# Moving three copies to VectorE, pairing two transposes of x, storing a row in one transfer, and reordering the last unit in a fused attention and FFN kernel

## The chip, the cores and the metric

The kernel runs on one core of a Trainium2 chip. The metric is the time of one execution on the device, in microseconds; the figure for a kernel is the median of its runs.

## What is computed

The input x has the shape (8, 512, 256): eight rows of 512 tokens with 256 channels. Both branches see the same layer-normalised x, and their results are added to x.

```python
xn = _layernorm(x, axis=-1)
x = x + attention(xn, Wq, Wk, Wv, Wo) + ffn(xn, SU_ug, SU_dp, Wscale_ug, Wscale_dp, W_up, W_gate, W_down)

# attention: 32 query heads, 8 key/value heads, head size 64, rotary embedding
scores = einsum('bgrtd,bgsd->bgrts', qg, k) / 8
allowed = (j <= i) & (i - j < 128)            # a sliding window of 128 keys
out = softmax(where(allowed, scores, -inf)) @ v
return out @ Wo

# ffn: Walsh-Hadamard transforms around a gated FFN, 256 -> 1024 -> 256
x = fwht(x * SU_ug) / 64
x = silu(x @ W_gate.T * s_gate) * (x @ W_up.T * s_up)
return fwht(x * SU_dp) / 64 @ W_down.T * s_down
```

## The kernel before, in words

Every projection is done with operands split in a high and a low fp32r part and three matmuls for each product. The transforms are folded into the weights once, at the start.

For each row b the work on TensorE (PE) has two stages. The first is the FFN: `hidden` (gate and up), `down`, and some projections of queries between them, and at its end `values(0)` and `values(1)`. The second is attention, written as a loop over `UNITS` = 17 units. Tile n is key/value head n // 4 with query block n % 4, four heads in one tile, so a row has 32 tiles; unit u works on the scores of tiles 2u and 2u+1, on the transposes of tiles 2u-2 and 2u-1, and on the product with the values of that pair. The text calls the place n = 2u or 2u+1 a slot.

Between these, PE does the fillers of each slot, which `fillers(b, n)` lists: projections of q and k, the value tiles 2 and 3 at slots 1 and 3 (`values`), the output projections (`project_out`, called wo), and at slots 22 and 24 the transposes of the next row's normalised x (`transposed_x`, part 0 and part 1). All of these results go to PROJ, which has two PSUM banks taken in turn, in the order of the list `USES`. `place` gives a use its bank; `bank` makes PE wait until the use before last, which had the same bank, has been read:

```python
def bank(*what):
    u = TURN[what]
    if u >= 2:
        pe.wait_ge(*has_read(u - 2))
    return PROJ[:, u % 2, :]
```

For x the reader is `x_low` on VectorE (DVE), which runs after `x_high` on ScalarE (ACT). `x_low(b + 1, 0)` stands in unit 11 and `x_low(b + 1, 1)` in unit 12, each between the two calls of `fold` of its unit.

The softmax of a tile passes from engine to engine: `scores` (PE) -> `fold` (DVE: mask, then the maximum) -> `exps` (ACT) -> `inverse_sum` (DVE) -> `normalise` (GpSimd, called POOL) -> `transposes` (PE, into the single PSUM buffer TR) -> `t_copy` (ACT, out of TR) -> `mask` (POOL) -> `values_mixed` (PE, into O and a half of TR) -> `o_copy` (ACT) -> `o_low` (DVE) -> `project_out`. The transposes of a tile wait for `t_copy` of the tile before; those of an even tile wait also for `tr_read`, the first of the two instructions of `o_low`.

`values_mixed` needs, beside v, two helpers: `v_step` (differences of neighbouring value tiles, by `value_step` on POOL) and `v_mix` (half of one tile and half of its neighbour). v_mix is made by `value_mix` on ACT: two copies of 64 partitions by 512, three times a row, once ahead of the units and after the exponentials of units 0 and 1.

The queue of SyncE (SP) issues nearly all transfers in an order written out by hand. At the end of a row it stores `acc` to `out` in two halves, each after the wo that completes it. POOL takes the next row's x into `acc` once both halves have landed.

Of the kernel before, what the change touches and what calls it, by code (L numbers as in the profile page):

```python
# [5 lines left out]
def attention_and_ffn_block(  # L6
# [82 lines left out]
    def fillers(b, n):  # L89

        found = []
        if n in (X_SLOT, X_SLOT + 2) and b + 1 < BATCH:
            found.append(("x", b + 1, 0, (n - X_SLOT) // 2))
        if n in (1, 3):
            found.append(("v", b, 0, 2 + n // 2))
        for part in range(2):
            found += [(kind, row, m, part) for kind, m, row in rope_jobs(b, n, part)]
        if n in WO_SLOTS:
            found.append(("wo", b, *WO_SLOTS[n]))
        return found  # L100
# [36 lines left out]
    with ctx:  # L137
# [167 lines left out]
        def wait_apart(eng, name, semaphore, value):  # L305

            eng.wait_ge(semaphore, value)
            eng.sem_inc(waited[name], 1)
# [6 lines left out]
        def _(sp):  # L315
# [60 lines left out]
            for b in range(BATCH):  # L376
# [69 lines left out]
                for part in range(2):  # L446
                    tiles_of_part = slice(2 * part, 2 * part + 2)
                    wait_apart(sp, "sp", wo_added, (b + 1) * 2 * NKV + 2 * NKV - 1 + part)
                    sp.dma_start(out[b, :, :].rearrange("(t p) c -> p t c", p=P)[:, tiles_of_part, :],
                                 acc[:, tiles_of_part, :]).then_inc(out_stored, 16)  # L450

            sp.wait_ge(out_stored, 16 * (2 * BATCH + 1))

        @block.gpsimd
        def _(pool):
# [48 lines left out]
            for b in range(BATCH):  # L504
# [27 lines left out]
                wait_apart(pool, "pool", out_stored, 2 * b * 16 + 16)  # L532
# [20 lines left out]
        def _(act):  # L553
# [60 lines left out]
            for b in range(BATCH):  # L614
# [5 lines left out]
                def value_mix(i):  # L620

                    act.wait_ge(v_done, b * TT + i + 1)
                    HP = P // 2
                    nc.scalar.activation(v_mix[0:HP, i - 1, :], v_sb[0:HP, i, :], ACT.Copy)
                    nc.scalar.activation(v_mix[HP:P, i - 1, :], v_sb[HP:P, i - 1, :], ACT.Copy).then_inc(v_mixed, 1)

# [57 lines left out]
                value_mix(1)  # L684
# [6 lines left out]
                for u in range(UNITS):  # L691
# [7 lines left out]
                    for c in range(CT):  # L699
                        if 2 * u == X_SLOT + 2 * c and b + 1 < BATCH:  # L700
                            x_high(b + 1, c)
# [10 lines left out]
                    if not u:  # L712
                        value_mix(2)
                    if u:
                        o_copy(u - 1)
                    if u == 1:
                        value_mix(3)

        @block.vector
        def _(dve):  # L720
# [126 lines left out]
            for b in range(BATCH):  # L847
# [65 lines left out]

                for u in range(UNITS):
                    if u:
                        inverse_sum(2 * u - 1)
                    if u >= 2:
                        o_low(b, u - 2)
# [5 lines left out]
                    if u < UNITS - 1:  # L924
                        fold(2 * u + 1)
                    for n in (2 * u, 2 * u + 1):
                        if not b and n in WQ_SPLIT_SLOT:
                            wq_low(WQ_SPLIT_SLOT[n])
                        if not b and n in WO_SPLIT_SLOT:
                            wo_low(WO_SPLIT_SLOT[n])  # L930
# [16 lines left out]
        def _(pe):  # L947
# [102 lines left out]
            for b in range(BATCH):  # L1050
# [131 lines left out]
                for u in range(UNITS):  # L1182
                    if u < UNITS - 1:
                        scores(2 * u)
                        scores(2 * u + 1)
                        if u:
                            transposes(2 * u - 2)
                        fill(2 * u)
                        if u:
                            transposes(2 * u - 1)  # L1190
                        fill(2 * u + 1)
                    else:
                        for n in (2 * u, 2 * u + 1):
                            fill(n)
                            transposes(n - 2)
# [54 lines left out]
```

## Time and profile before

| | |
|---|---|
| median of 3 runs | 1291.69 us (1289.8 to 1294.12) |
| the profiled execution, its own time | 1289.8 us |
| its span | 1287.8 us |
| granted TensorE clock, mean over the span | 0.998 |
| PE busy | 1251.1 us (97%) |
| DVE busy | 904.7 us (70%) |
| ACT busy | 779.5 us (61%) |
| POOL busy | 645.9 us (50%) |
| HBM traffic | 66 GB/s over the span |

Rows 1 to 6 take 154.2 to 155.9 us each. The span is the time from the first to the last record of the profile; the execution's own time has 2.0 us more around it. Where a view of the timeline is read, times count from the start of the span. The stretches below are of row 3, unless the text says otherwise. Its attention units begin at 552.87 us.

### The profile page before, as it was taken

Reading aid. Unit: us, or ns where it says so; the run is one execution under the profiler, and the core shown is the slowest. Engines: PE = TensorE matmul, PEld = TensorE weight load, DVE = VectorE, ACT = ScalarE, POOL = GpSimd, SP = SyncE. Lnnn points to the kernel's source line nnn. Section 1 sums busy time; section 2 is a strip of 40 time slices with the busy share of each in tenths; the row PEclk is TensorE's granted clock in tenths of the full one; section 3 lists DMA queues with packets and bytes.
Section 4 is the critical chain, followed back from the end, with each engine's and each line's share of the span. In section 5 each row is a group of like instructions: output and inputs, shape, how many; then the busy total and the mean of one; then the engine's idle time right before and its main releaser. Section 6 shows DMA issues by size and latency. Waiting matters only on the chain.

```text
span 1287.8 us, 38049 instructions
## 1 busy us (share of the span) xinstructions
PE 1251.1 (97%) x14568; PEld 1062.1 (82%) x14568; DVE 904.7 (70%) x1616; ACT 779.5 (61%) x2862; POOL 645.9 (50%) x655
## 2 busy tenths in 40 slices
PE   7899999999999999999999999999999999999997
PEld 4677888888888888878888888888888888888886
DVE  5667984588746886478854788557884588745875
ACT  3366773677627776277753877447773676626775
POOL 5326663376524664256542665317653366624663
PEclk9999999999999999999999999999999999999999
DMA  6315534145241441523414243323434144241431
GB/s 222 84 57 158 164 117 144 56 112 152 69 147 42 134 129 46 147 75 108 133 60 122 84 143 90 105 76 113 129 92 125 51 115 150 63 143 36 133 97 51
DMA packets 72354, 137.56 MB, mean 107 GB/s; under 512 B 15600, under 2 KB 29424, under 8 KB 72176
## 3 DMA queue, kind: packets, MB, share of 16 engines
q1 hardware_dynamic: 71040, 134.41, 34.8%
q8 instruction: 117, 1.92, 0.6%
q10 hardware_dynamic: 1136, 0.73, 0.2%
q14 instruction: 61, 0.50, 0.1%
HBM read 72.17 MB, written 12.58 MB: 66 GB/s over the span
## 4 chain that ended last, share of the span: by engine, by line
PE 86%; ACT 5%; DVE 4%; issue 2%; SPq 1%; DMA 1%; POOL 1%; DVEq 0%; POOLq 0%
PE PROJ L950 15%; PE PROJ L952 15%; PE PROJ L951 15%; PE S L1101 11%; PE TR L1115 9%; PE O L1132 5%; PE O L1144 4%; PE TR L1132 4%; ACT e_sb L639 3%; PE S L950 2%; PE S L951 2%; PE S L952 2%; PE S L1026 1%; ACT pt_sb L649 1%; SPq L395 1%
## 5 line engine op out<-in xcount | busy, mean ns | idle before, releaser
L639 ACT ACTIVATE e_sb<-S,negmax 128x128 f32<-128x128 f32 x1024 | 364.7, 381 | 24.7 <-DVE negmax L878 22.2
L509 POOL TENSOR_TENSOR e_sb<-e_sb,rinv 128x512 f32<-128x512 f32 x256 | 264.9, 1041 | 49.1 <-DVE rinv L883 48.9
L517 POOL TENSOR_SCALAR_AFFINE_SELECT p_cur<-pt_sb 128x512 f32<-128x512 f32 x192 | 122.5, 641 | 247.9 <-ACT pt_sb L649 247.9
L649 ACT ACTIVATE pt_sb<-TR 128x512 f32<-128x512 f32 x256 | 154.8, 605 | 136.9 <-PE TR L1115 136.6
L767 DVE TENSOR_TENSOR prod<-PROJ,rope_sb 128x1024 f32<-128x1024 f32 x160 | 193.2, 1212 | 63.4 <-PE PROJ L952 46.5
L639 ACT ACTIVATION_READ_ACCUMULATOR e_sb<-S,negmax 128x1 f32 x1024 | 224.9, 220 | 0.0
L878 DVE TENSOR_REDUCE negmax<-S 128x4 f32<-128x512 f32 x256 | 177.0, 692 | 8.9
L1101 PE MATMUL S<-k_stack,q_stack 64*64 64x64 f32 (+2 forms) x5632 | 180.6, 266 | 1.3 <-ACT e_sb L639 1.3
L485 POOL TENSOR_TENSOR qy<-prod 128x512 f32<-128x512 f32 x64 | 82.6, 1291 | 179.6 <-DVE prod L767 167.0
L633 ACT ACTIVATE staging_rest<-PROJ,scale_gu_sb 128x512 f32<-128x512 f32 x64 | 44.2, 690 | 209.3 <-PE PROJ L952 205.1
L1101 PEld LDWEIGHTS S<-k_stack,q_stack 64*64 64x64 f32 x5632 | 161.7, 133 | 8.5 <-ACT e_sb L639 5.3
L1115 PE MATMUL TR<-ident,e_sb 128*128 128x128 f32 x1024 | 159.7, 279 | 7.6 <-ACT pt_sb L649 6.7
L950 PE MATMUL PROJ<-wo_ring,o_hi 128*128 128x256 f32 x512 | 154.7, 302 | 2.1 <-issue 1.3
L1115 PEld LDWEIGHTS TR<-ident,e_sb 128*128 128x128 f32 x1024 | 116.4, 141 | 43.4 <-issue 17.9
L951 PE MATMUL PROJ<-wo_ring,o_hi 128*128 128x256 f32 x512 | 144.5, 282 | 0.0
L952 PE MATMUL PROJ<-wo_ring,o_lo 128*128 128x256 f32 x512 | 144.3, 282 | 0.0
L854 DVE SCALAR_TENSOR_TENSOR p_cur<-PROJ,scale_gu_sb,staging_rest 128x512 f32<-128x512 f32 x64 | 48.0, 751 | 133.5 <-PE PROJ L952 133.5
L871 DVE COPY_PREDICATED S<-diagonal_key,S 128x512 f32<-128x512 int8 x192 | 131.7, 686 | 0.0
L950 PE MATMUL PROJ<-xt_hi,wq_ring 128*128 128x512 f32 x256 | 111.0, 434 | 2.8 <-DVE prod L767 2.0
L1132 PE MATMUL O<-pt_sb,v_sb 128*64 128x128 f32 x1024 | 105.9, 285 | 3.6 <-ACT pt_sb L649 3.6
L950 PE MATMUL PROJ<-xt_hi,wgu_hi 128*128 128x512 f32 x256 | 103.5, 404 | 2.5 <-DVE p_cur L854 2.4
L524 POOL TENSOR_TENSOR v_step<-v_sb 128x512 f32<-128x512 f32 x24 | 31.0, 1292 | 142.8 <-ACT v_sb L618 142.8
(102 smaller groups left out, 2899.8 us busy)
## 6 DMA issues: line engine op xcount, KB each, us to landing
q_stack<-qy SPq DMA_DIRECT2D x512, 64.0 KB, 2.0
wq_ring<-wq_split_d SPq DMA_DIRECT2D x56, 512.0 KB, 4.7
wo_ring<-wo_split_d SPq DMA_DIRECT2D x56, 512.0 KB, 3.6
k_stack<-ky SPq DMA_DIRECT2D x256, 64.0 KB, 2.8
x_in<-x SPq DMA_DIRECT2D x8, 512.0 KB, 4.2
wq_split_d<-wq_ring SPq DMA_DIRECT2D x8, 512.0 KB, 4.1
wo_split_d<-wo_ring SPq DMA_DIRECT2D x8, 512.0 KB, 4.5
out<-acc SPq DMA_DIRECT2D x16, 256.0 KB, 4.3
```

The lines of the kernel that those rows point to most:

```text
L509: nc.gpsimd.tensor_tensor(e, e, r, ALU.mult).then_inc(norm_done, 1)
L639: last = nc.scalar.activation(e_sb[:, n % 2, r, :], s_heads(n, 1)[:, r, :], ACT.Exp, bias=negmax[:, n % 2, r:r + 1], accum_out=rowsum[:, n ...
L649: nc.scalar.activation(pt_sb[:, n % 4, :, :], TR[:, :, :], ACT.Copy).then_inc(t_copied, 1)
L767: nc.vector.tensor_tensor(prod[:, 2 * part:2 * part + 2, :], both, rope_sb[:, :, :], ALU.mult).then_inc(prod_done, 1)
L871: nc.vector.copy_predicated(own.rearrange("p r (a k) -> p r a k", a=2), diagonal_key[:, :, :].rearrange("p r (a k) -> p r a k", a=2), diagonal
L878: nc.vector.tensor_reduce(negmax[:, n % 2, :], own, axis=AX.X, op=ALU.max, negate=True).then_inc(max_done, 1)
L950: nc.tensor.matmul(dst, lhs[0], rhs[0], start=first, stop=False)
L951: nc.tensor.matmul(dst, lhs[0], rhs[1], start=False, stop=False)
L952: return nc.tensor.matmul(dst, lhs[1], rhs[0], start=False, stop=last)
L1101: last = nc.tensor.matmul(dst[:, at:at + (blocks - 1) * step + 1:step, :], q_stack[rows, g % 2, slot, i * P + a * HP:i * P + (a + 1) * HP] ...
L1115: last = nc.tensor.transpose(TR[:, r, :], e_sb[:, n % 2, r, :], ident[:, :])
L1132: last = nc.tensor.matmul(O_half[a][odd * D:(odd + 1) * D, s, :, :], v, pt_sb[:, (2 * pair + s) % 4, odd:REP:2, a * HP:(a + 1) * HP], star ...
```

## The change

There are four edits. (1) Both transposes of x go to slot 22, after its other fillers; `x_high(1)` on ACT goes behind `o_copy` of unit 11. The places of `x_low` on DVE stay. (2) The output row is stored by one transfer after the last wo. (3) `value_mix` goes from ACT to DVE, with `value_mix(1)` behind the folds of unit 0, `value_mix(2)` behind those of unit 1, and `value_mix(3)` ahead of `o_low` in unit 2. (4) In unit 16 PE does `transposes(31)` ahead of the filler of slot 33 (wo of head 7, part 0) and not behind it.

```diff
     def fillers(b, n):
         found = []
-        if n in (X_SLOT, X_SLOT + 2) and b + 1 < BATCH:
-            found.append(("x", b + 1, 0, (n - X_SLOT) // 2))
...
         if n in WO_SLOTS:
             found.append(("wo", b, *WO_SLOTS[n]))
+        if n == X_SLOT and b + 1 < BATCH:
+            found += [("x", b + 1, 0, c) for c in range(CT)]
...
# SP
-                for part in range(2):
-                    tiles_of_part = slice(2 * part, 2 * part + 2)
-                    wait_apart(sp, "sp", wo_added, (b + 1) * 2 * NKV + 2 * NKV - 1 + part)
-                    sp.dma_start(out[b, :, :].rearrange("(t p) c -> p t c", p=P)[:, tiles_of_part, :],
-                                 acc[:, tiles_of_part, :]).then_inc(out_stored, 16)
+                wait_apart(sp, "sp", wo_added, (b + 1) * 2 * NKV + 2 * NKV)
+                sp.dma_start(out[b, :, :].rearrange("(t p) c -> p t c", p=P),
+                             acc[:, :, :]).then_inc(out_stored, 16)
...
# ACT
-                value_mix(1)
...
-                    for c in range(CT):
-                        if 2 * u == X_SLOT + 2 * c and b + 1 < BATCH:
-                            x_high(b + 1, c)
+                    if 2 * u == X_SLOT and b + 1 < BATCH:
+                        x_high(b + 1, 0)
...
-                    if not u:
-                        value_mix(2)
                     if u:
                         o_copy(u - 1)
-                    if u == 1:
-                        value_mix(3)
+                    if 2 * u == X_SLOT and b + 1 < BATCH:
+                        x_high(b + 1, 1)
...
# DVE
+                def value_mix(i):
+                    dve.wait_ge(v_done, b * TT + i + 1)
+                    HP = P // 2
+                    nc.vector.tensor_copy(v_mix[0:HP, i - 1, :], v_sb[0:HP, i, :])
+                    nc.vector.tensor_copy(v_mix[HP:P, i - 1, :], v_sb[HP:P, i - 1, :]).then_inc(v_mixed, 1)
+
                 for u in range(UNITS):
                     if u:
                         inverse_sum(2 * u - 1)
+                    if u == 2:
+                        value_mix(3)
                     if u >= 2:
                         o_low(b, u - 2)
...
                     if u < UNITS - 1:
                         fold(2 * u + 1)
+                    if u < 2:
+                        value_mix(u + 1)
...
# PE
                         if u:
                             transposes(2 * u - 2)
                         fill(2 * u)
-                        if u:
-                            transposes(2 * u - 1)
-                        fill(2 * u + 1)
                     else:
-                        for n in (2 * u, 2 * u + 1):
-                            fill(n)
-                            transposes(n - 2)
+                        fill(2 * u)
+                        transposes(2 * u - 2)
+                    if u:
+                        transposes(2 * u - 1)
+                    fill(2 * u + 1)
```

## Rows read from the trace of the kernel before

**Rows 1.** Page, part 1: busy time of each engine.

```profile
PE 1251.1 (97%) x14568; PEld 1062.1 (82%) x14568; DVE 904.7 (70%) x1616; ACT 779.5 (61%) x2862; POOL 645.9 (50%) x655
```

**Rows 2.** Page, part 4: chain that ended last, by engine.

```profile
PE 86%; ACT 5%; DVE 4%; issue 2%; SPq 1%; DMA 1%; POOL 1%; DVEq 0%; POOLq 0%
```

**Rows 3.** Waits of PE, whole span: total us, times, longest.

```profile
PE TR L1115 <- ACT pt_sb L649: 6.7, 12, 1.2
PE O L1144 <- POOL p_cur L517: 4.8, 3, 2.2
```

**Rows 4.** Timeline of PE, units 11 and 12: start, us, instruction, [idle before].

```profile
626.99 0.60 PE L981 MATMUL PROJ<-ident,xn 128*128 128x128 f32 x4
627.93 0.63 PE L1115 MATMUL TR<-ident,e_sb 128*128 128x128 f32 x4 [0.34 <-ACT pt_sb L649]
628.32 0.36 PE L950 MATMUL PROJ<-wo_ring,o_hi 128*128 128x256 f32 x1
...
630.22 0.44 PE L1132 MATMUL O<-pt_sb,v_sb 128*64 128x128 f32 x4 [0.23 <-ACT pt_sb L649]
...
633.24 0.60 PE L981 MATMUL PROJ<-ident,xn 128*128 128x128 f32 x4
633.59 0.36 PE L950 MATMUL PROJ<-wo_ring,o_hi 128*128 128x256 f32 x1
```

**Rows 5.** Timeline of DVE in the same units.

```profile
628.31 0.69 DVE L723 TENSOR_TENSOR xt_lo<-PROJ,xt_hi 128x512 fp32r<-128x512 f32 x1 [0.38 <-ACT xt_hi L573]
...
633.63 0.69 DVE L878 TENSOR_REDUCE negmax<-S 128x4 f32<-128x512 f32 x1
634.56 0.69 DVE L723 TENSOR_TENSOR xt_lo<-PROJ,xt_hi 128x512 fp32r<-128x512 f32 x1 [0.23 <-ACT xt_hi L573]
```

**Rows 6.** Timeline of PE, unit 16.

```profile
659.94 0.60 PE L1115 MATMUL TR<-ident,e_sb 128*128 128x128 f32 x4
660.29 0.36 PE L950 MATMUL PROJ<-wo_ring,o_hi 128*128 128x256 f32 x1
...
661.81 0.60 PE L1115 MATMUL TR<-ident,e_sb 128*128 128x128 f32 x4
```

**Rows 7.** Chain in order of time, unit 11 of the last row.

```profile
1245.17 0.60 PE TR L1115 x4
...
1246.54 0.63 PE TR L1115 x4
```

**Rows 8.** Groups by line and shape, ACT: count, busy us, mean ns, idle before.

```profile
L624 ACT ACTIVATE v_mix<-v_sb 64x512 f32<-64x512 f32 x24 | 15.1, 628 | 0.5
```

**Rows 9.** Timeline of all engines, units 0 to 2.

```profile
556.74 0.18 DVE L883 RECIPROCAL rinv<-rowsum 128x4 f32<-128x4 f32 x1 [0.24 <-ACT e_sb L639]
...
563.32 2.06 POOL L509 TENSOR_TENSOR e_sb<-e_sb,rinv 128x512 f32<-128x512 f32 x2
...
563.78 0.65 ACT L618 ACTIVATE v_sb<-PROJ 128x512 f32<-128x512 f32 x1
...
564.75 0.42 DVE L723 TENSOR_TENSOR o_lo<-TR,o_hi 128x256 fp32r<-128x256 f32 x1 [0.60 <-ACT o_hi L655]
...
565.29 0.42 PEld L1115 LDWEIGHTS TR<-ident,e_sb 128*128 128x128 f32 x4 [0.28 <-issue]
565.33 1.30 POOL L524 TENSOR_TENSOR v_step<-v_sb 128x512 f32<-128x512 f32 x1
```

**Rows 10.** One line of DVE, all instances: duration ns min/median/max.

```profile
L750 DVE TENSOR_SCALAR xn<-x_in,moments,rstd x32: 381/406/887, 13.0 to 1088.7; 128x256 f32<-128x256 f32 x32
```

**Rows 11.** Timelines of DVE and of POOL, end of unit 10.

```profile
624.40 0.88 DVE L750 TENSOR_SCALAR xn<-x_in,moments,rstd 128x256 f32<-128x256 f32 x1
...
624.09 1.04 POOL L509 TENSOR_TENSOR e_sb<-e_sb,rinv 128x512 f32<-128x512 f32 x1
```

**Rows 12.** Store, rows 0 to 6, then last row: time to landing, min/median/max.

```profile
DMA to landing us min/median/max: 4.1/4.3/4.6
...
DMA to landing us min/median/max: 2.2/2.2/2.2
```

More of the change, by code:

```diff
@@ L445, in _ @@
                     load_wo(b + 1, 1)
-                for part in range(2):
-                    tiles_of_part = slice(2 * part, 2 * part + 2)
-                    wait_apart(sp, "sp", wo_added, (b + 1) * 2 * NKV + 2 * NKV - 1 + part)
-                    sp.dma_start(out[b, :, :].rearrange("(t p) c -> p t c", p=P)[:, tiles_of_part, :],
-                                 acc[:, tiles_of_part, :]).then_inc(out_stored, 16)
-            sp.wait_ge(out_stored, 16 * (2 * BATCH + 1))
+                wait_apart(sp, "sp", wo_added, (b + 1) * 2 * NKV + 2 * NKV)
+                sp.dma_start(out[b, :, :].rearrange("(t p) c -> p t c", p=P),
+                             acc[:, :, :]).then_inc(out_stored, 16)
+            sp.wait_ge(out_stored, 16 * (BATCH + 1))
         @block.gpsimd
@@ L530, in _ @@
                 pool.wait_ge(x_loaded, b * 16 + 16)
-                wait_apart(pool, "pool", out_stored, 2 * b * 16 + 16)
+                wait_apart(pool, "pool", out_stored, b * 16 + 16)
                 nc.gpsimd.tensor_copy(acc[:, :, :], x_in[:, :, :]).then_inc(acc_init, 1)
@@ L618, in v_copy @@
                     nc.scalar.activation(v_sb[:, i, :], PROJ[:, bank, :], ACT.Copy).then_inc(v_done, 1)
[L620 to L625, printed above, removed]
                 def silu(j):
```

## The prediction

> **What bounds the kernel now.** I read the page's busy times first: PE is busy 97% of the span, the others 50% to 70% [rows 1]. The chain that ended last says the same: 86% of it is PE [rows 2]. PE is idle for 36.7 us in all (the span of 1287.8 less 1251.1), part of it before the first matmul, so there is hardly any idle time in which a new wait of PE could hide. The list of PE's waits tells where the rest is; the largest waits are those of the transposes for ACT's copy, 6.7 us, and for POOL's masked tile, 4.8 us in three of the eight rows [rows 3]. Then I read the timelines of PE and of its suppliers around each edit. The rule for the sum is: what makes PE start its next instruction later costs that time once a row, and what leaves PE's order and readiness alone costs nothing. PE's granted clock is 0.998 over the span, so no price depends on it. My sum is made against the profiled execution's own 1289.8 us, which is 1.9 us under the median of 1291.7; the added time is put on the median.
>
> **Edit 1, both transposes of x in slot 22.** What it gives: part 1 of x takes PE 0.35 us (633.24 to 633.59), and in slot 22 it falls in the idle 0.34 us in which PE waits for `t_copy(20)` [rows 4]. So 0.35 us go from unit 12, and the transposes of tile 21 still start at 627.93. What it costs: the order of uses becomes x0, x1, wo(4,0), wo(4,1). Both PROJ banks now hold x, so wo(4,0) must wait for `x_low(0)` and wo(4,1) for `x_low(1)`, where before each followed at once.
>
> - Unit 11. `x_low(0)` ends at 628.31 + 0.69 = 629.00 [rows 5]. From the end of a DVE instruction to PE's start I take 0.12 us: the first `o_low` ends at 564.75 + 0.42 = 565.17 and PE's load that waited for it starts at 565.29 [rows 9]. So wo(4,0) starts at 629.12, not 628.32: 0.80 later. The values of the pair start at 630.22 after an idle 0.23 for `t_copy(21)` [rows 4]; this idle time takes up 0.23. Net 0.57.
> - Unit 12. The call of `x_low(1)` is still behind `fold(24)`, whose maximum ends at 633.63 + 0.69 = 634.32. Its start no longer waits for `x_high` (0.23 before), so it runs from 634.32 to 635.01 [rows 5], and wo(4,1) starts at 635.13. Before it started at 633.59 [rows 4]. Net 1.54, with the 0.35 gained already in it.
>
> Together 2.11 a row, and seven rows have a next x: **14.8 us**. Moving `x_high(1)` costs nothing: ACT sits idle behind `o_copy`. The bounds are narrow, as all comes from the same rows: if PE took 0.3 us less per row through an earlier second fold it would be 12; I see no way above 15.5.
>
> **Edit 4, the last unit.** TR is one buffer. Where two tiles are transposed with nothing in between, the last row shows the price: the starts are 1245.17 and 1246.54, 1.37 us apart, as the second waits for ACT's copy of the first [rows 7]. In unit 16 before, the filler of slot 33 stood there: transposes(30) at 659.94, wo at 660.29, transposes(31) at 661.81 [rows 6], so the first group took 0.35 of PE's time. Now it takes 1.37 and the filler comes later at its full length: 1.02 a row. In the seven rows with a next one nothing gives this back, as the next row's gate matmuls follow and already lay between transposes(31) and their values. 7 x 1.02 = **7.1 us**. In the last row the filler now covers the copy of tile 31, which was a wait of about the same size, so I take 0.1.
>
> **Edit 3, `value_mix` on DVE.** It takes six activations of 0.63 us a row from ACT [rows 8], and they lie in ACT's idle time or behind work that is not late: DVE's maximum is what `exps` waits for. Only in row 0, where ACT also splits weights in unit 1, does PE wait long for `t_copy(0)`, 1.2 us, the longest wait of that kind [rows 3]; I take them back. It adds six copies of 64 x 512 to DVE, of a form that the trace lacks. The nearest row is the normalisation, one source in SBUF and 256 elements: 381 ns at least [rows 10], the lower bound. The upper one is ACT's 628 ns [rows 8]. I take 0.5 a copy, between the bounds, and 0.95 for a pair, as neighbours on DVE overlap a little.
>
> `value_mix(1)` and (2) stand between the folds and `inverse_sum`. The first makes the reciprocal at 556.74 [rows 9] later by some 0.6, hidden by about 0.2 us of PE's slack; the second is hidden, because DVE idles before that reciprocal. `value_mix(3)` is not hidden. It waits for the copy of value tile 3 (ACT, 563.78, 0.65) and stands ahead of `o_low(0)`, and PE's transposes of tile 2 wait for the first half of `o_low(0)`: it ends at 565.17, PE's load starts at 565.29 after an idle 0.28 [rows 9]. No slack is left there. With free copies `o_low` would start at about 564.3 + 0.95 = 565.2, 0.45 late.
>
> But the copies are not free of POOL. The normalisation has two sizes: 0.38 us alone, and 0.88 where POOL runs. At 624.40 it starts while POOL's multiplication runs from 624.09 to 625.13, and it ends at 625.28, 0.15 after it [rows 10, 11]. In unit 2 POOL is full: two multiplications from 563.32 to 565.38, then `value_step(3)` for 1.30 [rows 9]. The first copy would end at about 565.5, let `value_step` in, and the second would end behind that, at about 566.8. `o_low` then starts at 566.8, not 564.75, and PE is 2.05 us late. The Trainium skill gives the reason (SBUF — State Buffer, "SBUF: two separate sides"): VectorE in a two-port mode and GpSimd take an exclusive lock for a whole instruction. By its page VectorE: DVE Perf Modes, "The perf-mode tier table", a copy of fp32 in SBUF is in such a mode; an estimate from its fixed 150 cycles is (256 + 150) / 0.96 = 423 ns a copy, and the sum would be 0.15 a row less. By the lock the sum is as above, without it the 0.45; the trace agrees with the lock for the normalisation.
>
> Eight rows of 2.05 make 16.4. Three rows have the wait of 4.8 us for POOL one unit later, set by q's transfers and not by PE [rows 3]; it shrinks as PE comes later, but the products of q3 come 0.45 later too, so I take 3.4 back. 16.4 - 3.4 - 1.2 = **11.8 us**.
>
> **Edit 2, the store.** Between rows nothing changes: SP's earlier entry for the next wo load already waits for the last wo, and the landing comes well ahead of POOL's copy. At the end it shows: the last half alone lands in 2.2 us, two halves together in 4.1 to 4.6 [rows 12]. One transfer of both should take near 4.2: **+2.0 us**, between 0.3 (the longer issue only) and 2.4.
>
> **The sum.** 14.8 + 7.1 + 0.1 + 11.8 + 2.0 = 35.8 us. 1289.8 + 35.8 = 1325.6 for the profiled execution, 1291.7 + 35.8 = **1327.5** for the median.
>
> **The rivals.**
>
> 1. The copies run freely beside POOL. For it: their operands are smaller in partitions than the normalisation's. Against: rows 10 and 11. Edit 3 then costs 8 x 0.45 - 1.2 = 2.4, 9.4 less than taken, and the time is 1318.1. Chance 0.20.
> 2. The lock costs more: the other two pairs also meet POOL, or a copy takes 0.63, so that the slack of 0.2 in unit 1 is overrun. One more microsecond a row: 1335.5. For it: POOL's 50% busy [rows 1]. Against: POOL has idle time where these copies stand. Chance 0.12.
> 3. Faster: ACT was PE's real supplier, and the pair of transposes fills its wait. That asks that PE never waits for `x_low`. The gain would be (0.34 + 0.23 + 0.35) x 7 [rows 4] + 1.2 = 7.6 us less, 1284.1. It decides if `x_low(1)` ends before 633.24; it stands behind a maximum that ends at 634.32 [rows 5], so this needs another order on DVE. Chance 0.03.
> 4. No change: PE's new waits fall into idle time that other waits leave, or later waits for ACT shrink by as much. For it: 36.7 us are idle in all. Against: a good part of that is at the start and the end, and little of the rest lies behind the edits. 1291.7. Chance 0.04.
>
> **How the numbers follow.** The forecast has 0.61. The range of 1314 to 1334 takes in the forecast and its own bounds (1.7 less for the store, 2 less for edit 1, 3 either way for the lock's second half), and rival 1; it leaves out rivals 3 and 4 and the upper end of rival 2. A change of under 0.3%, about 4 us, can't be told from none. All cases but rivals 3 and 4 are slower: slower 0.93, same 0.04, faster 0.03.
>
> **What the changed profile would show.** Edit 1: PE's matmuls of `project_out` wait for DVE `xt_lo`, 14 times, about 0.7 and 1.8 us each. Edit 4: seven more waits of 0.78 of the transposes for ACT `pt_sb`. Edit 3: copies on DVE of 0.4 to 0.5 us alone and over 1 us in unit 2, and transposes of tile 2 about 2 us later than the scores before them. Edit 2: one store of 512 KB landing in about 4.2 us. The prediction is wrong if PE meets no wait for `xt_lo`, or if the rows grow by less than 3 us each.

## The result, and the profile after

| | before | after |
|---|---|---|
| median of 4 runs each, us | 1290.74 | 1326.79 (1322.61 to 1328.13) |
| ratio, 95% interval | | 1.0271 [1.0238, 1.0305]: slower |
| profiled execution, us | 1289.8 | 1322.25 |
| its span, us / granted clock of PE | 1287.8 / 0.998 | 1320.5 / 0.995 |

The changed kernel is 36.1 us slower by the medians and 32.5 us slower by the two profiled executions. The forecast was 1327.5 in the median (1314 to 1334), and 35.8 us in the sum. The five executions of the changed kernel are ordered by PE's granted clock: 1322.25 and 1322.61 us at 0.995, 1325.61 at 0.993, 1327.97 and 1328.13 at 0.991. The profiled one is the fastest; what that hides comes below.

Busy times, then the engines' shares of the chain that ended last, of the changed kernel:

```profile
PE 1257.2 (95%) x14568; PEld 1063.4 (81%) x14568; DVE 939.3 (71%) x1664; ACT 751.9 (57%) x2814; POOL 647.9 (49%) x655
...
PE 84%; DVE 8%; ACT 6%; issue 2%; DMA 1%; ACTq 0%; DVEq 0%
```

Against [rows 1, 2]: PE is idle for 1320.5 - 1257.2 = 63.3 us, 26.6 more than before, and DVE stands in the chain with 8%. PE's own busy time rose by 6.1 us although it runs the same matmuls. Some of them took longer, which a wait doesn't explain; where, comes below. The list of PE's waits (line waited for: total us, times, longest) names the idle part:

```profile
PE TR L1113 <- DVE o_lo L710: 15.8, 8, 2.5
PE PROJ L948 <- DVE xt_lo L710: 14.6, 14, 1.6
PE TR L1113 <- ACT pt_sb L640: 9.3, 12, 0.8
```

The first two are new. Of [rows 3], the wait for ACT's copies has grown from 6.7 to 9.3 (eight of 0.78 in the last unit are new, the seven of 0.34 in unit 11 and the one of 1.2 in row 0 are gone), and the 4.8 us for POOL's masked tile are gone altogether.

**Edit 1 in the timelines.** PE in row 3 (start, us, instruction, [idle before]), where [rows 4] had wo(4,0) and wo(4,1) starting with no wait:

```profile
639.10 0.63 PE L1113 MATMUL TR<-ident,e_sb 128*128 128x128 f32 x4
...
640.22 0.38 PE L948 MATMUL PROJ<-wo_ring,o_hi 128*128 128x256 f32 x1 [0.49 <-DVE xt_lo L710]
...
641.84 0.44 PE L1130 MATMUL O<-pt_sb,v_sb 128*64 128x128 f32 x4
...
644.37 0.63 PE L1113 MATMUL TR<-ident,e_sb 128*128 128x128 f32 x4
...
646.59 0.39 PE L948 MATMUL PROJ<-wo_ring,o_hi 128*128 128x256 f32 x1 [1.59 <-DVE xt_lo L710]
```

And DVE, which answers to [rows 5]:

```profile
639.48 0.69 DVE L710 TENSOR_TENSOR xt_lo<-PROJ,xt_hi 128x512 fp32r<-128x512 f32 x1 [0.37 <-ACT xt_hi L571]
...
645.25 0.69 DVE L865 TENSOR_REDUCE negmax<-S 128x4 f32<-128x512 f32 x1
645.86 0.68 DVE L710 TENSOR_TENSOR xt_lo<-PROJ,xt_hi 128x512 fp32r<-128x512 f32 x1
```

The first `x_low` ends at 640.17 and wo(4,0) starts 0.05 later; the second stands behind the maximum, ends at 646.54, and wo(4,1) starts 0.05 later.

**Edit 3.** The two lines of copies, all instances (ns min/median/max, first and last start):

```profile
L905 DVE COPY v_mix<-v_sb x24: 387/409/1190, 88.3 to 1214.3; 64x512 f32<-64x512 f32 x24
L906 DVE COPY v_mix<-v_sb x24: 423/424/1394, 88.7 to 1215.5; 64x512 f32<-64x512 f32 x24
```

DVE in units 1 and 2 of row 3, beside [rows 9]: a pair that runs alone, then `value_mix(3)`:

```profile
572.21 0.41 DVE L905 COPY v_mix<-v_sb 64x512 f32<-64x512 f32 x1
572.63 0.42 DVE L906 COPY v_mix<-v_sb 64x512 f32<-64x512 f32 x1
...
575.00 1.19 DVE L905 COPY v_mix<-v_sb 64x512 f32<-64x512 f32 x1 [0.31 <-ACT v_sb L616]
576.20 1.39 DVE L906 COPY v_mix<-v_sb 64x512 f32<-64x512 f32 x1
577.63 0.42 DVE L710 TENSOR_TENSOR o_lo<-TR,o_hi 128x256 fp32r<-128x256 f32 x1
```

POOL at the same time, and PE's transposes of tile 2:

```profile
573.86 2.06 POOL L507 TENSOR_TENSOR e_sb<-e_sb,rinv 128x512 f32<-128x512 f32 x2
575.87 1.44 POOL L522 TENSOR_TENSOR v_step<-v_sb 128x512 f32<-128x512 f32 x1
```
```profile
578.20 0.63 PE L1113 MATMUL TR<-ident,e_sb 128*128 128x128 f32 x4 [1.89 <-DVE o_lo L710]
```

The first copy ends at 576.19, 0.27 after POOL's multiplications (575.92); `value_step` is let in, and the second copy ends at 577.59, 0.28 after it (577.31). `value_step` takes 1.44 us beside the copy, and 1.30 without it in [rows 9].

**Edit 4**, PE in unit 16, where [rows 6] had the filler between the two groups of transposes:

```profile
672.96 0.60 PE L1113 MATMUL TR<-ident,e_sb 128*128 128x128 f32 x4
...
674.34 0.63 PE L1113 MATMUL TR<-ident,e_sb 128*128 128x128 f32 x4 [0.78 <-ACT pt_sb L640]
674.72 0.36 PE L948 MATMUL PROJ<-wo_ring,o_hi 128*128 128x256 f32 x1
```

**Edit 2.** The store of the last row, min/median/max of its landing ([rows 12]: 2.2 for the last half):

```profile
DMA to landing us min/median/max: 2.9/2.9/2.9
```

**Where the 32.7 us of span are.** I took the starts of all groups of transposes in both traces (Tn is that of `transposes(n)`) and compared the distances between them, row by row. Everything between T6 and T20 and between T24 and T30 is unchanged within 0.02 us in rows 1 to 7. What differs:

| stretch | before | after | us |
|---|---|---|---|
| T20 to T22, rows 0 to 6 | 6.25 | 6.71 | +3.2 |
| T22 to T24, rows 0 to 6 | 7.23 | 8.63 | +9.8 |
| T30 to the next row's T0, rows 1 to 6 | 54.9 | 55.8 to 56.3 | +6.4 |
| the same, row 0 | 55.87 | 55.88 | 0.0 |
| T1 to T2, rows 1 to 7 | 4.47 | 6.39 | +13.5 |
| T0 to T2, row 0 | 7.75 | 8.92 | +1.2 |
| T2 to T4, rows 0, 4 and 5 | 6.75 | 8.32 | +4.7 |
| T4 to T6, all rows | 6.50 to 8.90 | 6.38 | -6.7 |
| T6 to T20, row 0 | 47.63 | 46.33 | -1.3 |
| T30 of the last row to the end | 11.24 | 12.23 | +1.0 |
| start to row 0's T0 | 89.84 | 90.83 | +1.0 |

The last line isn't the change's. In the fourteen profiled executions of this text the first T0 lies between 89.5 and 94.4. In eight of them PE's granted clock fell to half once or twice between 38 and 55 us, and they have the eight latest, 91.3 and more; the six others, both kernels compared here among them, have 89.5 to 90.9. Kernels with and without each edit stand on both sides.

The line T2 to T4 holds 4.7 of the 6.1 us by which PE is busier, and T6 to T20 of row 0 gives 1.3 back. The rest is of another kind: it lies mostly between T20 and T24 (2.4 us) and behind T30 (1.3), where new waits stand. A matmul's record there is 0.28 us long and the next starts 0.12 us after it, so the first part of each wait counts as busy. In rows 0, 4 and 5 nothing waits longer there than in rows 1 to 3, and PE is busy throughout. Stretches of row 4 behind its wait for `o_low` (us, then busy us (and instructions) of PE, PEld, DVE, ACT, POOL; PE's granted clock; DMA's share; GB/s; 737 to 738 is left out):

```profile
735.00:737.00 2.00, 0.19 (x4) 0.00 (x0) 1.96 (x4) 0.00 (x0) 2.00 (x2) 1.00 0.76 263
738.00:739.00 1.00, 1.00 (x5) 0.78 (x4) 1.00 (x2) 0.66 (x3) 1.00 (x2) 0.71 0.36 88
739.00:740.00 1.00, 1.00 (x6) 0.80 (x5) 0.94 (x2) 1.00 (x8) 0.45 (x1) 0.50 0.51 125
740.00:741.00 1.00, 1.00 (x4) 0.88 (x4) 0.78 (x2) 0.73 (x4) 0.00 (x0) 0.50 0.42 107
741.00:742.00 1.00, 1.00 (x4) 0.77 (x3) 0.53 (x1) 1.00 (x8) 0.79 (x2) 0.58 0.28 64
742.00:744.00 2.00, 2.00 (x39) 1.47 (x41) 1.31 (x2) 0.45 (x4) 0.86 (x1) 1.00 0.19 46
```

PE idles for 1.9 us, works again, and then its clock is granted at 0.50 for some 3 us, that is 1.2 instead of 2.4 GHz. That costs 8.32 - 6.74 = 1.58 us. In row 3, behind the same wait, it stays at 1.00:

```profile
578.00:580.00 2.00, 1.80 (x10) 1.58 (x11) 1.97 (x5) 0.80 (x2) 2.00 (x3) 1.00 0.43 110
580.00:582.00 2.00, 2.00 (x11) 1.38 (x10) 1.72 (x4) 2.00 (x11) 0.59 (x2) 1.00 0.45 109
```

The kernel before has one such drop, in row 0, behind its own wait of 2.2 us for POOL; it is the 1.3 us that T6 to T20 gives back. No edit took it away: the profiled executions of numbers 1, 2 and 4 below don't have it either, with 46.33 us in that stretch of row 0, and number 7 has it again.

```profile
114.00:116.00 2.00, 2.00 (x7) 1.61 (x6) 1.93 (x5) 1.60 (x8) 0.48 (x1) 0.50 0.47 125
```

### The profile page after: what moved, and what is told of

The parts are those of the page before. It is cut to its first block, busy times and chain, and to the rows that moved or that the text cites. A ratio compares the mean times of both kernels' runs of the same rounds, so it can differ in the third digit from the quotient of the medians.

```text
span 1320.5 us, 38033 instructions
## 1 busy us (share of the span) xinstructions
PE 1257.2 (95%) x14568; PEld 1063.4 (81%) x14568; DVE 939.3 (71%) x1664; ACT 751.9 (57%) x2814; POOL 647.9 (49%) x655
## 3 DMA queue, kind: packets, MB, share of 16 engines
q8 instruction: 117, 1.92, 0.6%
## 4 chain that ended last, share of the span: by engine, by line
PE 84%; DVE 8%; ACT 6%; issue 2%; DMA 1%; ACTq 0%; DVEq 0%
PE PROJ L948 15%; PE PROJ L950 15%; PE PROJ L949 15%; PE S L1099 10%; PE TR L1113 9%; PE O L1130 5%; PE O L1142 4%; PE TR L1130 4%; ACT e_sb L630 3%; PE S L948 2%; PE S L950 2%; PE S L949 2%; ACT pt_sb L640 1%; DVE S L863 1%; DVE v_mix L906 1%
## 5 line engine op out<-in xcount | busy, mean ns | idle before, releaser
L754 DVE TENSOR_TENSOR prod<-PROJ,rope_sb 128x1024 f32<-128x1024 f32 x160 | 193.2, 1211 | 57.0 <-PE PROJ L950 56.9
L948 PE MATMUL PROJ<-wo_ring,o_hi 128*128 128x256 f32 x512 | 155.0, 303 | 16.0 <-DVE xt_lo L710 14.6
L948 PEld LDWEIGHTS PROJ<-wo_ring,o_hi 128*128 128x128 f32 x512 | 97.7, 191 | 21.2 <-DVE xt_lo L710 18.0
L781 DVE TENSOR_TENSOR acc<-PROJ,acc 128x512 f32<-128x512 f32 x128 | 87.5, 684 | 31.1 <-PE PROJ L950 31.0
```

The lines of the kernel that those rows point to most:

```text
L754: nc.vector.tensor_tensor(prod[:, 2 * part:2 * part + 2, :], both, rope_sb[:, :, :], ALU.mult).then_inc(prod_done, 1)
L948: nc.tensor.matmul(dst, lhs[0], rhs[0], start=first, stop=False)
```

## The experiments

Twelve kernels in four groups; each is compared with runs of the kernel before on its own chip (medians 1289.76, 1290.57, 1289.22 and 1290.36 us). Line numbers shift by a few from kernel to kernel.

**1. Edit 1 alone.** Against the kernel before:

```diff
-        if n in (X_SLOT, X_SLOT + 2) and b + 1 < BATCH:
-            found.append(("x", b + 1, 0, (n - X_SLOT) // 2))
...
+        if n == X_SLOT and b + 1 < BATCH:
+            found += [("x", b + 1, 0, c) for c in range(CT)]
```

with `x_high(b + 1, 1)` behind `o_copy(u - 1)` as in the change.

> The kernel before with edit 1 alone (both transposes of x in slot 22, x_high(1) behind o_copy). If the PROJ bank is the cause: 14 waits of TensorE for xt_lo of about 0.5 and 1.6 us, unit 11 to 12 longer by about 0.5 and unit 12 by about 1.4 us in seven rows, so 13 us more than the kernel before (ratio near 1.010). If the whole change costs its time elsewhere and these waits only take the place of others: within 4 us of the kernel before.

Measured: 1303.77 us, 1.0107 [1.0078, 1.0137]; T20 to T22 6.71, T22 to T24 8.63, the same as in the whole change. The waits of PE:

```profile
PE PROJ L951 <- DVE xt_lo L724: 14.6, 14, 1.6
```

It is the whole change's wait to the tenth. The edit costs 1.86 us a row, 13.0 us. T4 to T6 stays at 6.4 to 8.95 here, so the relief of that stretch in the whole change isn't this edit's. (In numbers 1, 2, 4 and 7 the eight stretches T4 to T6 add up to 56.3 to 56.9 us, and to 57.8 in the kernel before.)

**2. Edit 2 alone.**

```diff
-                for part in range(2):
-                    tiles_of_part = slice(2 * part, 2 * part + 2)
-                    wait_apart(sp, "sp", wo_added, (b + 1) * 2 * NKV + 2 * NKV - 1 + part)
...
+                wait_apart(sp, "sp", wo_added, (b + 1) * 2 * NKV + 2 * NKV)
```

> The kernel before with edit 2 alone (one store per row). By the prediction's term 2.0 us more; by the landing seen in the changed kernel (2.9 us for 512 KB against 2.2 us for 256 KB) 0.7 us more. Either is too small for the timed ratio, so the landing of the last store in the profile decides. A rival: the single transfer lands later between rows and GpSimd's copy of x into acc waits for it; then a row grows by over 1 us.

Measured: 1291.51 us, 1.0013 [0.9997, 1.003]. The last store lands in 2.94 us, 0.8 later than its half did (2.15); the rows between are as before. The interval holds 0.8 us (0.06%) and also none. The landing took 2.94 in all three profiled kernels with one store. With halves the last one took 2.15 in nine of eleven, but 3.17 in number 1 and 2.66 in number 3, with nothing in those edits that explains it.

**3. Edit 3 alone.**

```diff
+                    if u == 2:
+                        value_mix(3)
                     if u >= 2:
                         o_low(b, u - 2)
...
+                    if u < 2:
+                        value_mix(u + 1)
```

> The kernel before with edit 3 alone (value_mix on VectorE). By the theory of the lock with GpSimd: 1.9 us of wait for o_lo at the transposes of tile 2 in every row, 15 to 16 us, less 6 to 7 us for GpSimd's waits in unit 3 and 1.4 us in row 0, plus 1.6 us for each row in which the granted clock falls after the wait: ratio 1.006 to 1.014. If VectorE's busy time alone were the cause (six copies of 0.42 us a row): about 2.5 us a row spread over units 0 to 2, with no single wait above 1 us.

Measured: 1302.88 us, 1.0094 [1.0065, 1.0122]. The waits of PE, and the copies:

```profile
PE TR L1114 <- DVE o_lo L711: 15.9, 8, 2.5
```
```profile
L906 DVE COPY v_mix<-v_sb x24: 384/410/1189, 88.3 to 1193.7; 64x512 f32<-64x512 f32 x24
L907 DVE COPY v_mix<-v_sb x24: 424/425/1394, 88.7 to 1194.9; 64x512 f32<-64x512 f32 x24
```

T1 to T2 is 6.39 again. T2 to T4 is 8.32 in rows 1 and 7 and 6.75 in the six others: the clock drops behind the same wait here too, but in other rows and in fewer. T4 to T6 is 6.38 in seven rows (7.94 in row 0), so the relief is this edit's.

**4. Edit 4 alone.**

```diff
                     else:
-                        for n in (2 * u, 2 * u + 1):
-                            fill(n)
-                            transposes(n - 2)
+                        fill(2 * u)
+                        transposes(2 * u - 2)
+                    if u:
+                        transposes(2 * u - 1)
+                    fill(2 * u + 1)
```

> The kernel before with edit 4 alone (transposes of tile 31 ahead of the filler of slot 33). Theory: one wait of 0.78 us for ACT's copy of tile 30 in each of eight rows, 1.02 us longer from row to row, 7 us in all (ratio 1.0055). Rival: the wait is given back in the next row's first gate matmuls, and the time is within 2 us of the kernel before.

Measured: 1295.85 us, 1.0047 [1.003, 1.0064]. PE's waits:

```profile
PE TR L1115 <- ACT pt_sb L649: 12.9, 20, 1.2
```

Eight more waits and 6.2 us more than in [rows 3]. From T30 of the last row to the end it is 0.2 us more. T30 to T31 is 1.38 in every row, and T31 to the next T0 54.52 in all seven. In rows 1 to 6 that is 1.0 us later than before, in row 0 nothing: there the filler of slot 33 had waited 0.72 us for the low half of its split weights, and the transposes now cover that wait.

The four ratios less 1 add up to 1.07 + 0.13 + 0.94 + 0.47 = 2.61%, and the four together cost 2.71 [2.38, 3.05]. The edits are additive within what these runs can tell.

**5. `value_mix(3)` behind the folds.** Edit 3, but the late pair of copies stands behind `fold(5)`, so `o_low(0)` isn't behind it:

```diff
-                    if u == 2:
-                        value_mix(3)
...
-                    if u < 2:
+                    if u < 3:
                         value_mix(u + 1)
```

> Edit 3 alone, but value_mix(3) stands on VectorE behind the two folds of unit 2 and not ahead of o_low. Theory (the place ahead of o_low costs the time): the wait of 1.9 us of the transposes of tile 2 for o_lo goes; instead the values of pair 1 wait for v_mix, as GpSimd rotates q3 then, by about 1.2 us a row. About 8 us above the kernel before (ratio near 1.006), against 12 to 13 us of edit 3 as it is. Rival (the copies cost PE their time wherever they stand): as edit 3 alone, 1.009.

Measured: 1293.26 us, 1.0022 [1.0012, 1.0032].

```profile
PE O L1129 <- DVE v_mix L907: 7.3, 8, 1.4
```

T1 to T2 is back at 4.46, and no drop of the clock shows. A wait of 0.9 us has taken its place in T2 to T4 (7.64), as the values of tile 3 now wait for the copies themselves. T4 to T6 is 6.38 in six of the eight rows. It gained more than expected: of the 0.94% of number 3, 0.22 are left. The copies aren't free here: over the eight rows T2 to T4 is 7.8 us longer than before, T4 to T6 5.1 shorter and T0 to T2 0.6 shorter. The position of the pair, not the move to DVE as such, is what makes the difference between 0.94 and 0.22.

**6. The same copies in an instruction that is slower alone.** Edit 3, with each copy written as a maximum over an axis of one element:

```diff
-                    nc.vector.tensor_copy(v_mix[0:HP, i - 1, :], v_sb[0:HP, i, :])
+                    nc.vector.tensor_reduce(v_mix[0:HP, i - 1, :], one(v_sb[0:HP, i, :]), axis=AX.X, op=ALU.max)
```

> Edit 3 alone, with each copy done as a maximum over an axis of one element: one source, the same values, the same place, but a slower instruction, about 0.69 us and not 0.42 us. If the time goes to the lock with GpSimd and a reduction does not take part in it: no copy above 0.8 us, both of unit 2 over after 1.4 us and not 2.6 us, and the wait for o_lo falls from 1.9 to about 0.7 us a row, so the kernel is faster than edit 3 alone though its copies are slower (ratio near 1.003). If VectorE's own time is the cause: the wait grows by 0.5 us a row and the ratio is 1.012.

Measured: 1298.88 us, 1.0061 [1.0041, 1.0081], between the two expectations. The copies and PE's waits:

```profile
L907 DVE TENSOR_REDUCE v_mix<-v_sb x24: 645/668/678, 90.0 to 1192.7; 64x512 f32<-64x512 f32 x24
L908 DVE TENSOR_REDUCE v_mix<-v_sb x24: 682/682/684, 90.7 to 1193.4; 64x512 f32<-64x512 f32 x24
```
```profile
PE TR L1116 <- DVE o_lo L711: 8.4, 8, 2.6
```

This is the experiment that tells the lock from its rival. Alone, this instruction takes 0.68 us and the copy 0.42. Beside POOL, in the same place and on the same operands, it still takes 0.68, and the copy 1.19 and 1.39; `value_step` takes 1.27 there, not 1.44. With the slower instruction T1 to T2 is 5.33, not 6.39, and PE's wait is about half. So about 1.1 of the 1.92 us a row is the mutual exclusion of DVE and POOL over and above a pair of 1.35 us, and copies that ran free at 0.42 would have cost less still. The ratio isn't lower because the longer pairs cost elsewhere: 0.3 us a row ahead of T0, and T4 to T6 has waits for POOL again (6.4 to 7.75). Row 0, where the wait is 2.6 us, also has a drop of the clock (T2 to T4 8.19). The intervals of numbers 3 and 6 overlap; the distances and the durations of the instructions tell them apart.

The Trainium skill's page SBUF — State Buffer ("SBUF: two separate sides") says that an operation of VectorE in a two-port mode and one of GpSimd shut each other out for a whole instruction; its page VectorE: DVE Perf Modes ("The perf-mode tier table") lists the reduction with its basic mode alone. Both traces agree: 0.41 becomes 1.19 for the copy, 0.68 stays 0.68 for the reduction.

**7. The x pair with its readers early.** Edit 1, but both `x_high` ahead of `exps(22)` and both `x_low` behind `fold(22)`:

```diff
# ACT, ahead of exps(22)
-                    for c in range(CT):
-                        if 2 * u == X_SLOT + 2 * c and b + 1 < BATCH:
+                    if 2 * u == X_SLOT and b + 1 < BATCH:
+                        for c in range(CT):
                             x_high(b + 1, c)
...
# DVE, behind fold(22)
-                    for part in range(2):
-                        if 2 * u == X_SLOT + 2 * part and b + 1 < BATCH:
+                    if 2 * u == X_SLOT and b + 1 < BATCH:
+                        for part in range(2):
                             x_low(b + 1, part)
```

> The kernel before with both transposes of x in slot 22, and both x_high ahead of exps(22) on ScalarE and both x_low behind fold(22) on VectorE. Theory (the banks wait for the late reader): wo(4,1) no longer waits (1.6 us before), wo(4,0) still waits about 0.6 us, and ScalarE's extra 0.5 us ahead of exps(22) delays t_copy(21) and the values of that pair by about 0.5 us: 3 to 6 us above the kernel before, against 14 us of edit 1 as it is. Rival (the pair of transposes itself is what costs): as edit 1, ratio 1.010.

Measured: 1291.54 us, 1.0003 [0.9988, 1.0018].

```profile
PE PROJ L950 <- DVE xt_lo L723: 3.5, 7, 0.5
```

T20 to T22 is 6.85 (+0.60), T22 to T24 6.79 (-0.44): 0.16 us a row instead of 1.86. I had expected 3 to 6 us in all; the pair in one slot costs about 1. So it isn't the pairing of the two transposes that cost 13 us, but that the release of the second bank stayed behind `fold(23)` and `fold(24)`.

**8. POOL's masks ahead of its rotations.** An attempt to take away the wait for `p_cur` in the kernel before:

```diff
                     for n in (2 * u - 2, 2 * u - 1):
-                        for kind, m, row in rope_jobs(b, n, 1):
-                            rotate(row, kind, m)
-                    for n in (2 * u - 2, 2 * u - 1):
                         if n >= 0 and n % TT:
                             mask(n)
+                    for n in (2 * u - 2, 2 * u - 1):
+                        for kind, m, row in rope_jobs(b, n, 1):
+                            rotate(row, kind, m)
```

> The kernel before with GpSimd's masks ahead of its rotations in each unit. Theory (the wait of 4.8 us for the masked tile in unit 3 of three rows comes from the rotation of q4 that stands ahead of the mask and waits for the transfers of q2): those waits go, and the units 3 take 6.4 us in all rows, 4 to 7 us less in all (ratio 0.995 to 0.997). Rival (the rotations, now later, delay the products on VectorE and the stacks of q and k): new waits of TensorE for prod or q_stack, and no gain or a loss.

Measured: 1489.06 us, 1.1536 [1.1511, 1.1562]: a loss, as the rival had it, but far larger than either expectation let one think, and PE's waits are for `o_lo`, not for `prod` or `q_stack`. DVE's and PE's waits:

```profile
DVE prod L767 <- POOL qy L487: 114.3, 32, 4.5
```
```profile
PE TR L1115 <- DVE o_lo L723: 126.7, 47, 3.0
```

The swap made a ring through four engines. A rotation now stands behind `mask(2u-1)`, which waits for ACT's copy of the newest transposes; DVE's next products wait for the rotation to free their buffer; `o_low` stands behind the products; and PE's next transposes wait for `o_low`. I had followed only the mask, not what stood behind it. The granted clock fell to 0.948 here.

**9. Stacks of q2 and k2 ahead of two weight transfers.** The other way to the same wait, in SP's order:

```diff
                 for m in (4, 5):
+                    if m == 5:
+                        stack_q(2)
+                        stack_k(2)
                     if not b:
                         save_wq(m - 2)
                     load_wq(b, m)
...
-                    for stack in order:
+                    for stack in order if n > 2 else ():
                         stack(n)
```

> The kernel before with one move in the queue of SyncE: the transfers of q2 and k2 to their stacks go ahead of the load of wq 5, which waits for the products of q3. Theory (GpSimd's rotation of q4 in unit 3 waits for q2's transfers, and the mask behind it makes TensorE wait): the waits for p_cur go, from transposes(4) to transposes(6) takes 6.4 us in every row instead of 6.5 to 8.9, 5 to 7 us less (ratio 0.995 to 0.996). Rival (the transfers are no earlier, as they also wait for the scores of tile 3, or the wait moves to wq 5): no change.

Measured: 1282.57 us, 0.9953 [0.994, 0.9966], faster than the kernel before. T4 to T6 is 6.39 in all eight rows and PE has no wait for `p_cur`. POOL's rotation of the next q in row 3, before and in this kernel:

```profile
575.27 1.28 POOL L485 TENSOR_TENSOR qy<-prod 128x512 f32<-128x512 f32 x1 [2.45 <-DMA q_stack<-qy]
```
```profile
568.32 1.30 POOL L488 TENSOR_TENSOR qy<-prod 128x512 f32<-128x512 f32 x1
```

The rotation had stood 2.45 us behind the transfers that read the buffer it writes, and the mask behind the rotation. This is the wait from which edit 3 drew its relief; here it goes without the price.

**10. Number 9 with `value_mix(1)` and (2) on DVE, (3) left on ACT.**

```diff
-                value_mix(1)
...
-                    if not u:
-                        value_mix(2)
...
+                    if u < 2:
+                        value_mix(u + 1)
```

> The move of the queue as in the run beside it, and value_mix(1) and (2) on VectorE while value_mix(3) stays on ScalarE. Theory: the first two pairs of copies stand where VectorE and GpSimd have idle time and cost nothing in rows 1 to 7; in row 0 the wait for ScalarE's copy in unit 1 goes, 1.4 us. Together 6 to 8 us less than before (ratio 0.994 to 0.995). Rival: the copies on VectorE delay the rotation of q3 and give the gain back.

Measured: 1283.04 us, 0.9958 [0.9945, 0.9971], the same as number 9 and not the 0.994 to 0.995 expected. In row 0, T0 to T1 fell from 3.25 to 1.90, but T1 to T2 rose by 0.87 and T2 to T4 by 0.69: the 1.36 us were given back within two units. Rows 1 to 7 are unchanged, so two of the three pairs can be moved for nothing, and there is nothing to gain by it.

**11. `value_mix(3)` copied twice.** Edit 3, with the late pair doubled, to lengthen PE's wait:

```diff
                     if u == 2:
+                        dve.wait_ge(v_done, b * TT + 4)
+                        nc.vector.tensor_copy(v_mix[0:P // 2, 2, :], v_sb[0:P // 2, 3, :])
+                        nc.vector.tensor_copy(v_mix[P // 2:P, 2, :], v_sb[P // 2:P, 2, :]).then_inc(v_first, 1)
+                        dve.wait_ge(v_first, b + 1)
                         value_mix(3)
```

> Edit 3 alone with the two copies of value_mix(3) done twice, to lengthen TensorE's wait for o_lo from 1.9 to 4 to 4.5 us in each row. If TensorE's granted clock falls after a long wait: the stretch from transposes(2) to transposes(4) takes 8.3 us and not 6.7 in all eight rows (two of eight with a wait of 1.9 us), and the kernel takes about 8 x 2.3 + 6 x 1.6 = 28 us more than edit 3 alone (ratio about 1.030). If the long stretches had another cause (transfers, GpSimd): they stay in one to three rows, and the ratio is about 1.023.

Measured: 1333.79 us, 1.035 [1.0336, 1.0365], granted clock 0.986.

```profile
PE TR L1119 <- DVE o_lo L712: 38.3, 8, 5.3
```

and PE in the windows at and behind this wait in row 3 (columns as above):

```profile
580.00:585.00 5.00, 0.86 (x28) 0.52 (x20) 4.91 (x5) 0.50 (x2) 4.68 (x4) 1.00 0.61 184
585.00:590.00 5.00, 4.43 (x17) 3.69 (x18) 4.69 (x8) 2.63 (x11) 0.63 (x1) 0.66 0.32 79
```

T2 to T4 is 8.31 to 9.54 in all eight rows, where it is 6.74 without a drop. So the drop belongs to the wait: with a wait of 1.9 us (2.5 in row 0) it comes in three rows of eight (whole change) or two (number 3), with one of 4.7 us in all. The eight stretches together take 68.6 us where those of before take 54.0: the drops cost 14.6 us on top of the waits. In rows 0 to 2 the low clock lasts twice as long as in the others and begins during the wait. The ratio lies above the 1.030 expected, since the wait grew by 2.8 us a row and not by 2.3, and some drops were longer.

**12. The whole change, with both readers mended** as in numbers 5 and 7. Against the changed kernel:

```diff
                     if 2 * u == X_SLOT and b + 1 < BATCH:
-                        x_high(b + 1, 0)
+                        for c in range(CT):
+                            x_high(b + 1, c)
...
-                    if u < 2:
+                    if u < 3:
                         value_mix(u + 1)
```

with both `x_low` behind `fold(22)` and the call of `value_mix(3)` ahead of `o_low` gone.

> The changed kernel, all four edits, with two orders mended: both x_high ahead of exps(22) and both x_low behind fold(22), and value_mix(3) behind the folds of unit 2. If the causes are the late reader of the PROJ bank and the copies ahead of o_low, their cost goes in the changed kernel as it did alone: what stays are edit 4 (0.47%), edit 2 (0.13%) and what the mended orders cost alone (0.03% and 0.22%), together a ratio of 1.008 to 1.009, 1301 us, 25 us under the changed kernel. If the edits only cost that much because other waits stood where they were, and act on one another: above 1.015.

Measured: 1302.81 us, 1.0102 [1.0083, 1.0122], granted clock 0.998.

```profile
PE TR L1110 <- ACT pt_sb L640: 9.3, 12, 0.8
PE O L1127 <- DVE v_mix L905: 7.1, 8, 1.3
PE PROJ L945 <- DVE xt_lo L709: 3.4, 7, 0.5
PE O L1139 <- POOL p_cur L515: 2.9, 3, 1.1
```

The single costs had added up to 0.85%, which this interval holds. Two orders on DVE and one on ACT take back 2.71 - 1.02 = 1.7%, some 22 of 36 us. What is left is mostly edit 4 (0.5%) and the wait for `v_mix`. Number 9 is the best version found.

## Why the prediction was right, and where it was not

The forecast was its likeliest case, and the median came 0.7 us from it. That is closer than the steps were: several misses cancel, and that they did is luck.

- **What bounds the kernel.** Shown. Wherever PE's order and readiness were left alone (T6 to T20, T24 to T30) the time didn't move by 0.02 us, and each later start came out at full size.
- **Edit 1: 14.8 forecast, 13.0 measured** (number 1 alone: the same). The mechanism is as told, and its count of 14 waits. Both terms were a little large: 0.57 a row was 0.46, and 1.54 was 1.40. From DVE's end to PE's start it was 0.05 us, not the 0.12 taken from another pair of instructions, and `x_low(1)` started 0.61 after the start of the maximum, not 0.69: neighbours on DVE overlap by 0.08 when neither waits.
- **Edit 4: 7.1 and 0.1 forecast, 6.4 and 0.2 measured.** The 1.02 a row is right in six rows. In row 0 it was nothing, since the filler had waited for a weight split that the wait for `pt_sb` now covers. The step used seven equal rows, and row 0 isn't equal.
- **Edit 3: 11.8 forecast, 12.6 measured** (T0 to T2 14.6, T2 to T4 4.7, T4 to T6 -6.7), and here the agreement is partly luck. The lock is shown by numbers 3 and 6, and its course is the one forecast: the first copy ends behind the multiplications, `value_step` gets in, the second ends behind it. PE was 1.92 late in a row, not 2.05, and that nearness hides two misses. The second copy ended 1.67 us behind POOL's multiplications, not 1.42, since a held copy ends 0.27 behind what holds it and not 0.15. But the multiplications ended 6.01 us after T0, where they had ended after 6.40: without `value_mix(1)` and (2) on ACT they come earlier, in number 10 as well, and the step had left them in their place. A copy alone took 0.42 us, not the 0.5 chosen between bounds, and a pair 0.84, 0.11 less than the 0.95 taken. By the Trainium skill (VectorE: DVE Perf Modes, "The TRN2 errata — SBUF-src ops pay a fixed extra latency per instruction" for the 150 cycles, "The perf-mode tier table" for the doubled rate), the estimate of 423 ns was the better one; the traces agree with 409 and 424. The 1.2 us of row 0 were mis-sized as well: T0 to T1 fell by 1.36 there, but 0.6 of it were lost again in T1 to T2, and number 10 shows that without the late pair nothing is left of it. Two further terms were wrong. The relief in T4 to T6 was 6.7 us, not 3.4 (5.2 in number 3, by the same profile of before): I counted the three listed waits and took some off, but the later start freed all eight rows of a delay. The other is that the step "PE's granted clock is 0.998 over the span, so no price depends on it" failed. A new wait of 1.9 us can bring a drop of its own, 1.58 us each, in three of eight rows here: 4.7 us that the sum doesn't have. An average over a span in which PE is hardly ever idle for long says nothing on what a longer wait does to the clock; the row to look at was row 0 of before, where a drop follows the wait of 2.2 us.
- **Edit 2: +2.0 forecast, +0.8 measured.** The term was mis-sized. The landings of 4.1 to 4.6 us in rows 0 to 6 [rows 12], from which it was taken, are of transfers among others (in row 2 of before 1.0 MB moved while a half landed, at the end 0.26 MB, the half alone). The lower bound of 0.3 was nearer.
- **Profiled execution and median.** The sum of 35.8 stood against a profiled 32.5 and a median 36.1. In the profiled execution the terms come to 13.0 + 6.6 + 12.6 + 0.8 = 33.0: they were too large by 2.8 together. The start added 1.0 and the drop that row 0 didn't have this time took 1.3, and neither is an edit's. The slower executions have a lower clock, 0.991 against 0.995, and the drops are the only term here that goes with the clock; how many rows dropped in those wasn't profiled, so that they explain those 3 to 6 us fits but isn't shown.
- **The rivals.** Free copies (0.20) fell with numbers 3 and 6. Their price was also taken too low: by [rows 9] the value tile is copied at 563.78 + 0.65 = 564.43, not 564.3, so a free pair would make `o_low` 0.63 late and not 0.45. A dearer lock (0.12) didn't come: the other two pairs take 0.41 and 0.42 a copy throughout, and number 10 shows that they cost nothing in rows 1 to 7. That the pair of transposes fills PE's wait (0.03) asked for another order on DVE; number 7 made that order, and got no loss but no gain either, since PE still waited 0.5 us for `x_low`. No change (0.04) fell with the four single edits, three of which cost time that is measured.

## What to carry to other kernels

When two uses of a ring of buffers are put next to each other, look at the reader that releases the second one and at what stands ahead of it in its engine's order: here that order was worth 12 us and the pairing itself about 1. An operation moved to a less busy engine should be priced where it will stand: beside what the engine runs that it can be shut out by (here POOL), and ahead of what. The same copies cost 12 us net in front of `o_low` and 3 behind the folds. Add to a new wait of the engine that bounds the kernel what the clock may do behind it, and count the rows one by one, since the first and the last have waits of their own that a shift can hide or free.

## What the runs showed of the hardware that was not expected

- PE's granted clock fell to half for some 3 us at a wait of 1.9 us (2.5 in row 0) in three rows of eight (whole change) and two of eight (edit 3 alone), and at one of 4.7 us in eight of eight; a drop cost 1.57 us or more. Such a wait doesn't always bring it: in number 1 neither one of 2.3 us for POOL nor seven of 1.6 us did. What decides between rows stays open. In the whole change it begins 0.4 to 1.3 us after PE has started work again, so the time is lost in busy matmuls and not in a wait.
- Exclusion between DVE and POOL stretches both: the copy from 0.42 to 1.19 and 1.39 us, and `value_step` to 1.44. A reduction over an axis of one element does the same copy in 0.68 us, beside POOL too, and leaves `value_step` at 1.27.
- The last store of 512 KB landed in 2.94 us (three kernels), one of 256 KB in 2.15 (nine of eleven; 2.66 and 3.17 in two): doubling the bytes mostly added 0.8. In rows 0 to 6 the 512 KB took 4.9 to 5.1 us.
